# The step from attention to gate-up: transposing the stream raw in the last attention pass, gathering it in three groups, and applying the LayerNorm when the tiles come back

**Profiler page.** One profiled execution on the slowest core, in us unless ns is written; L12 is line 12 of the kernel. 1 busy time (PEld: TensorE's weight loads), 2 busy tenths in 40 slices (PEclk: granted clock), 3 DMA queues, 4 the chain that ended last, 5 costly groups with the idle time before them and its releaser, 6 DMA issues.

```text
span 779.4 us, 13345 instructions
## 1 busy us (share of the span) xinstructions
PE 618.1 (79%) x4489; PEld 355.9 (46%) x4489; DVE 611.3 (78%) x1101; ACT 364.3 (47%) x475; POOL 319.8 (41%) x331
## 2 busy tenths in 40 slices
PE   0540287798989898652899999999999639999997
PEld 0530163455555555442455555555555325555453
DVE  0799887688888898887578878878886588888882
ACT  0583277899999998941211121122112114343431
POOL 6567502455655655431312111111210056677761
PEclk9785589999999999985899999999999959999999
DMA  5864741122222222155300000000000001111112
GB/s 155 344 235 164 248 138 31 46 87 74 68 77 68 80 66 74 33 169 164 108 1 1 0 0 0 0 0 0 1 28 0 1 0 44 66 55 54 55 56 81
DMA packets 35832, 55.99 MB, mean 72 GB/s; under 512 B 6240, under 2 KB 20576, under 8 KB 35280
## 3 DMA queue, kind: packets, MB, share of 16 engines
q1 hardware_dynamic: 31648, 37.19, 14.9%
q0 software_dynamic: 4144, 18.29, 6.8%
HBM read 30.94 MB, written 18.22 MB: 63 GB/s over the span
## 4 chain that ended last, share of the span: by engine, by line
PE 35%; DVE 31%; issue 13%; ACT 9%; DMA 5%; POOL 4%; SPq 1%; DVEq 1%; POOLq 0%; ACTq 0%
PE PS L953 20%; PE PS L1007 9%; DVE H L1410 4%; ACT H L1134 3%; DVE mixed L1384 2%; DVE XG L1724 2%; DMA w_gu<-in_w_gu_t,idx_in 2%; DVE XG L1725 2%; POOL w_down L496 1%; PE PS L994 1%; DVE w_gu L1338 1%; DVE H L1311 1%; DVE H L1403 1%; DVE XG L1307 1%; POOL H L534 1%
## 5 line engine op out<-in xcount | busy, mean ns | idle before, releaser
L953 PE MATMUL PS<-w_gu,mixed 128*128 128x464 f16 (+1 forms) x1152 | 229.8, 359 | 5.4 <-DVE mixed L1610 4.6
L953 PEld LDWEIGHTS PS<-w_gu,mixed 128*128 128x128 f16 x1152 | 112.3, 98 | 114.8 <-issue 8.3
L1007 PE MATMUL PS<-w_down,qa_all 128*128 128x512 f16 (+1 forms) x352 | 105.7, 382 | 3.7 <-DVE mixed L1764 2.5
L542 POOL TENSOR_TENSOR H<-H 128x1024 f16<-128x1024 f32 x32 | 76.5, 2391 | 61.2 <-ACT H L1140 60.6
L1384 DVE TENSOR_REDUCE mixed<-PS 128x2 f32<-128x1024 f32 x64 | 77.9, 1217 | 10.7 <-PE PS L771 5.8
L601 POOL TENSOR_TENSOR qa_all<-qa_all,a_blk 128x512 f32<-128x512 f32 x16 | 16.9, 1057 | 155.8 <-DVE qa_all L1531 155.8
L1215 ACT ACTIVATE mixed<-PS,sc 128x464 f32<-128x464 f32 (+1 forms) x48 | 30.6, 637 | 105.1 <-PE PS L953 105.1
L1134 ACT ACTIVATE H<-PS 128x1024 f32<-128x1024 f32 x64 | 65.7, 1026 | 11.0 <-PE PS L796 10.3
L1140 ACT CAST H<-H 128x1024 f16<-128x1024 f32 x64 | 67.1, 1048 | 1.5
L1617 DVE SCALAR_TENSOR_TENSOR H<-PS,sc,mixed 128x464 f32 (+3 forms) x48 | 33.3, 693 | 43.9 <-ACT mixed L1215 43.7
L815 PEld LDWEIGHTS PS<-mixed,H 128*128 128x128 f16 x1536 | 53.8, 98 | 30.4 <-issue 26.3
(11 more groups left out here) (193 smaller groups left out, 1145.6 us busy)
## 6 DMA issues: line engine op xcount, KB each, us to landing
H<-h_blk SPq DMA_DIRECT2D x192, 32.0 KB, 1.8
wt_scratch<-H SPq DMA_DIRECT2D x10, 512.0 KB, 2.6
H<-in_x SPq DMA_DIRECT2D x16, 256.0 KB, 5.1
qa_all<-in_ctx_in SPq DMA_DIRECT2D x16, 256.0 KB, 2.7
x_scratch<-H SPq DMA_DIRECT2D x16, 256.0 KB, 2.0
xt_scratch<-H SPq DMA_DIRECT2D x16, 256.0 KB, 2.9
xg<-x_scratch SPq DMA_DIRECT2D x16, 256.0 KB, 2.7
out_y<-xg SPq DMA_DIRECT2D x16, 256.0 KB, 2.1
```

The source lines that it names most:

```text
L542: nc.gpsimd.tensor_tensor(p_lo[slot], p32[half], p_hi[slot], ALU.subtract).then_inc(p_lower_ready[half], 1)
L953: last = nc.tensor.matmul(PS[:, 2 * w + slot, 0:w_n], a[u][:, jt * P:(jt + 1) * P], b[:, cc:cc + w_n], start=(k == 0), stop=(k == 3 * NT - 1))
L1007: last = nc.tensor.matmul(PS[:, 6 + u, :], a[u][0:r, it * P:(it + 1) * P], b[0:r, it * N:(it + 1) * N], start=(it == 0 and k == 0), stop=( ...
```

**Starting point.**

| | before |
|---|---|
| time, median of 3 runs | 781.87 us (781.66 to 783.73) |
| the profiled execution, its own time | 781.19 us |
| its span in the trace | 779.4 us |
| PE busy | 618.1 us (79%) |
| DVE busy | 611.3 us (78%) |
| ACT busy | 364.3 us (47%) |
| POOL busy | 319.8 us (41%) |
| mean granted PE clock | 0.922 of full speed |

**Task.**

```python
x = x + tanh(g_xattn) * xattn(layernorm(x), ctx, ctx, ...)     # 32 batches of 64 channels x 512
x = x + tanh(g_ffn) * ffn(layernorm(x), w_gate, w_up, w_down, ri_in, ri_mid)

def layernorm(x):                      # over the last axis, 512
    return (x - mean(x)) / sqrt(var(x) + 1e-5)

def xattn(Q, K, V):                    # per batch
    q, k, v = Wq @ Q + bq, Wk @ K + bk, Wv @ V + bv
    return gamma * (v @ softmax(q.T @ k).T) + V

def ffn(x):                            # x2: 2048 tokens x 512
    g = max(max(abs(x2)) / 2688, 1e-8)         # one number for all the tokens
    A = fp8_block_qdq((x2 / g)[:, ri_in])      # blocks of 16 along the gathered axis,
                                               # the last 128 columns twice (value and rest)
    gate, up = A @ Wg.T * g, A @ Wu.T * g      # 1376 columns each
    h = silu(gate) * up
    ...                                        # h is quantised the same way, then down-projected
```

**Modification.**

- The stream is transposed and stored raw, straight from X: no `normalise_x1` and no `max_x1`. Tiles 0 to 5 go out within the last attention pass, where DVE makes the copies from PSUM; tiles 6 to 11 follow with ACT's copies; tiles 12 to 15 come behind the two first returning tiles on PE and ACT. The transposes use three PSUM banks in turn instead of two.
- `xt_scratch` has three groups instead of two halves: tiles 0 and 1, tiles 2 to 7, tiles 8 to 15, each with its own gathers. Those of the first group are issued within the last pass.
- A returned tile is normalised by ACT in PSUM (`normalise_back`), once per tile, ahead of the block maxima.
- In place of the largest absolute value of each normalised tile, DVE takes the maximum and the minimum of each row of the raw tile (`extremes`), two reduces per tile, in the odd batches of every attention pass; scaling and shifting these ends gives the same largest value.
- The LayerNorm's factors of x1 are made once for 16 tiles after attention, instead of twice for 8, the first of which stood in the last pass.
- The maximum over the partitions goes over a PE transpose and a DVE reduce instead of POOL's all-reduce.
- ACT casts the first quantised tile (`a_hi(0, 0)`) ahead of its step for the second tile.

```diff
--- before.py
+++ after.py
@@ -86,8 +86,9 @@
         return min(P, HID - it * P)
 
     wt_scratch = nc.dram_tensor("wt_scratch", (HID, 2 * N), F32, kind="Internal").ap()
-    HALF = TOK // 2
-    xt_scratch = [nc.dram_tensor(f"xt_scratch{i}", (N, HALF), F32, kind="Internal").ap() for i in range(2)]
+    GROUPS = [0, 2, 8, 16]
+    xt_scratch = [nc.dram_tensor(f"xt_scratch{g}", (N, (hi - lo) * P), F32, kind="Internal").ap()
+                  for g, (lo, hi) in enumerate(zip(GROUPS, GROUPS[1:]))]
...
 
+        A_TOPS = PS[:, 2, 0:P]
+
+        def x1_bank(t):
+            return PS[:, (6, 0, 1)[(t - 2) % 3] if t >= 2 else 6, :]
...
             load_ctx(0, 0)
@@ -449,12 +455,15 @@
             load_ctx(1, 0)
             passes_ahead(sp, attention_pass)
             for t in range(TILES):
-                if t == E:
+                if t == 2:
+                    store_x1(PAIRS - 2, 1)
+                if t == E + 4:
                     store_x1(PAIRS - 1, 0)
                     store_x1(PAIRS - 1, 1)
-                sp.wait_ge(x1_staged, t + 1)
-                half, c = divmod(t * P, HALF)
-                sp.dma_start(xt_scratch[half].rearrange("(a p) t -> p a t", p=P)[:, :, c:c + P],
+                g = max(k for k in range(3) if GROUPS[k] <= t)
+                c = (t - GROUPS[g]) * P
+                sp.wait_ge(x1_staged[t // E], t % E + 1)
+                sp.dma_start(xt_scratch[g].rearrange("(a p) t -> p a t", p=P)[:, :, c:c + P],
                              xts[t % 4].rearrange("p (a t) -> p a t", a=NT)).then_inc(x1t_stored[t % 4], 16)
             sp.wait_ge(x1_stored, TILES * 16)
...
@@ -535,6 +544,15 @@
                                         bass.IndirectOffsetOnAxis(ap=idx_mid[0:r, it:it + 1], axis=0)).then_inc(gu_regathered, 16)
             pool.wait_ge(ln_scales, 1)
 
+            def gather_group(g):
+                lo, hi = GROUPS[g], GROUPS[g + 1]
+                for i in range(min(4, hi)):
+                    pool.wait_ge(x1t_stored[i], (hi - i + 3) // 4 * 16)
+                for jt in range(NT):
+                    pool.indirect_dma_start(XG[:, jt * TOK + lo * P:jt * TOK + hi * P], None, xt_scratch[g],
+                                            bass.IndirectOffsetOnAxis(ap=idx_in[:, jt:jt + 1],
+                                                                      axis=0)).then_inc(x_gathered[g], 16)
+
             def p_lower(ii, n, half):
...
                     if n % 2 == 1 and a1 <= ahead:
                         residual_base(i1, u1)
+                    if ahead == 0 and n == 2:
+                        gather_group(0)
 
             split_max(0, 0)
             split_max(0, 1)
             residual_base(0, 0)
             passes_ahead(pool, attention_pass)
 
-            def gather_half(half):
-                for i in range(4):
-                    pool.wait_ge(x1t_stored[i], (half + 1) * PAIRS // 4 * 16)
-                for jt in range(NT):
-                    c = jt * TOK + half * HALF
-                    pool.indirect_dma_start(XG[:, c:c + HALF], None, xt_scratch[half],
-                                            bass.IndirectOffsetOnAxis(ap=idx_in[:, jt:jt + 1],
-                                                                      axis=0)).then_inc(x_gathered[half], 16)
-
-            gather_half(0)
-            pool.wait_ge(a_max_rows, 1)
-            nc.gpsimd.partition_all_reduce(A_MAX, sc[:, 25:26], P, RMAX).then_inc(a_max_all, 1)
-            pool.wait_ge(x1_transposed, TILES)
+            gather_group(1)
+            pool.wait_ge(q_projected, TILES)
             xg_v = XG[:, :].rearrange("p (a t) -> p a t", a=NT)
...
             add_outliers(0, 0)
+            pool.wait_ge(x_gathered[1], NT * 16)
             copy_out(1, 0)
             gate_up_tile(0, 0, 2)
-            gather_half(1)
+            gather_group(2)
             gate_up_tile(0, 1, 2)
-            pool.wait_ge(x_gathered[1], NT * 16)
+            pool.wait_ge(x_gathered[2], NT * 16)
...
@@ -841,7 +853,11 @@
                     more1 = n < 3 or ahead >= 1
                     if more2:
                         scores(i2b, n2, 0)
+                    if ahead == 0 and n == 0:
+                        x1_transpose(0)
                     scores_less_max(ii, n, 0)
+                    if ahead == 0 and n >= 2:
+                        x1_transpose(3 * n - 3)
                     if b == 0 and a2 <= ahead:
                         project_q(i2, u2)
                     if not (first and n == 0):
@@ -856,6 +872,8 @@
                     if more2:
                         scores(i2b, n2, 1)
                     scores_less_max(ii, n, 1)
+                    if ahead == 0 and n >= 2:
+                        x1_transpose(3 * n - 2)
                     if b == 0 and a2 <= ahead:
                         project_k(i2, u2)
                     if b == 1:
@@ -865,19 +883,26 @@
                             out_transpose(ip, up, g + 2 if more1 else g + 1)
                     if not (first and n == 0):
                         product_v(ipb, np_, 1)
-                    if ahead == 0 and n >= 2:
-                        x1_transpose(2 * n - 4)
-                        x1_transpose(2 * n - 3)
+                    if ahead == 0 and n < 2:
+                        x1_transpose(1 + n)
+                    if ahead == 0 and n == 2:
+                        x1_transpose(5)
 
             def x1_transpose(t):
 
-                pe.wait_ge(x1_normalised, t + 1)
-                if t >= 2:
-                    pe.wait_ge(x1_staged, t - 1)
-                else:
+                pe.wait_ge(x1_ready[t % 2], t // 2 + 1)
+                if t <= 2:
+                    pe.wait_ge(v_upper_ready, TILES if t == 2 else TILES - 1)
+                    pe.wait_ge(v_lower_ready, TILES if t == 2 else TILES - 1)
+                if t in (1, 2):
+                    pe.wait_ge(x1_staged[0], t)
+                elif t in (3, 4):
                     pe.wait_ge(maxima_ready[1], 4 * PAIRS)
+                elif t >= 5:
+                    pe.wait_ge(x1_staged[(t - 3) // E], (t - 3) % E + 1)
                 for nt in range(NT):
-                    last = nc.tensor.transpose(PS[:, t % 2, nt * P:(nt + 1) * P], xn[t % 2][:, nt * P:(nt + 1) * P], ident[:, :])
+                    last = nc.tensor.transpose(x1_bank(t)[:, nt * P:(nt + 1) * P], X[:, t * N + nt * P:t * N + (nt + 1) * P],
+                                               ident[:, :])
                 last.then_inc(x1_transposed, 1)
 
 
@@ -906,18 +931,13 @@
             pe.wait_ge(w_lower, 3 * IT)
             passes_ahead(pe, attention_pass)
             product_v(PAIRS - 1, 3, 0)
-            x1_transpose(4)
+            x1_transpose(E)
             product_v(PAIRS - 1, 3, 1)
-            x1_transpose(5)
+            x1_transpose(E + 1)
             pe.wait_ge(x1_ready[0], PAIRS)
             out_transpose(PAIRS - 1, 1, PAIRS * 4)
-
-
-            for t in range(6, TILES):
-                x1_transpose(t)
-
-
-            pe.wait_ge(x1_staged, TILES)
+            x1_transpose(E + 2)
+            x1_transpose(E + 3)
 
             def gathered_back(ii, u):
                 since(pe, gathered_out[u], ii)
@@ -970,7 +990,12 @@
                     gate_up(ii, u, 2)
 
             gathered_back(0, 0)
+            pe.wait_ge(a_max_rows, 1)
+            nc.tensor.transpose(A_TOPS, sc[:, 25:26].broadcast_to([P, P]), ident[:, :]).then_inc(a_max_all, 1)
             gathered_back(0, 1)
+            for t in range(E + 4, TILES):
+                x1_transpose(t)
+            pe.wait_ge(x1_staged[1], E)
             a_transpose(0, 0)
...
@@ -1161,19 +1186,14 @@
                     if b == 1 and a1 <= ahead:
                         v_upper(i1, u1)
                     p_upper(ii, n, 1)
-                    if ahead == 0:
-                        if n == 0:
-                            sqrt_var(2, 0, E)
-                        if n >= 2:
-                            x1_out(2 * n - 4)
-                            x1_out(2 * n - 3)
 
             def x1_out(t):
 
                 act.wait_ge(x1_transposed, t + 1)
-                if t >= 4:
-                    act.wait_ge(x1t_stored[t % 4], t // 4 * 16)
-                nc.scalar.copy(xts[t % 4], PS[:, t % 2, :]).then_inc(x1_staged, 1)
+                act.wait_ge(x1t_stored[t % 4], t // 4 * 16)
+                if t == E - 2:
+                    act.wait_ge(x1_staged[0], t)
+                nc.scalar.copy(xts[t % 4], x1_bank(t)).then_inc(x1_staged[t // E], 1)
 
             act.wait_ge(constants_set, 11)
             act.wait_ge(ln_scales, 1)
@@ -1195,12 +1215,25 @@
             residual_start(0, 0)
             passes_ahead(act, attention_pass)
 
-            for t in range(4, E):
+            x1_out(E - 2)
+            x1_out(E - 1)
+            nc.scalar.activation(ln_a[:, 0:1], rstd[:, 0:1], ACT.Sqrt)
+            for t in range(E, E + 4):
                 x1_out(t)
-            sqrt_var(3, E, TILES)
...
```

(176 more changed lines are left out.)

**After the run.** Change in run time: -1.7%.

| | before | after |
|---|---|---|
| time, median of 4 runs | 782.29 us (781.66 to 783.73) | 769.30 us (767.50 to 769.57) |
| ratio, with its 95% interval | | 0.9827 (0.9806 to 0.9847) |
| span of the profiled execution | 779.4 us | 767.6 us |
| DVE busy | 611.3 us | 615.8 us |
| ACT busy | 364.3 us | 369.4 us |

The kernel is 13.0 us faster; the forecast was 16 us, 766 us with a range of 760 to 773. Both kernels do about the same work (DVE is even 4.5 us busier); what went is waiting between attention and gate-up.

The account below looks back on a forecast made before the run. It took a serial chain from the last attention residual to the first gate-up matmul to bound the kernel. Terms: 13.5 + 3 + 1 - 1.5 = 16 us less, so 766 us, 760 to 773 in 8 cases of 10.

Parts of the forecast that it names:

- serial chain: From the last attention residual (340.6 us) to the first gate-up matmul (374.0 us): this chain binds the kernel, no engine is full.
- Block scaling: Behind the last residual: scaling starts some 6.5 us after it instead of 20.0, about 13.5 us less.
- The last pass: Last attention pass: factor chain and table loads leave ACT and DVE, normalise and maximum shrink; an estimated 3 us less.
- The swap on ACT: Between attention and gate-up: the swapped order of ACT's steps gives about 1 us.
- transfers and staging: Stores of tiles 8 to 11 share DMA with the second gather, tiles 12 to 15 staged first: 1.5 us lost.
- the two reduces: Steady attention passes: their 1.28 us fit into DVE's wait of 1.41 us ahead of v_lower, so nothing is charged.
- The strongest way to the other side: Odd batches: the reduces overrun DVE's wait, 14 times 1.3 = 18 us lost, with the gain 784 us.
- Gate-up: The matmuls behind the chain: bound by PE, and stays as it is.

**Why the prediction was right, and which of its terms were off.**

**The main cause.** The kernel is 13.0 us faster because the first tile can be scaled 6.3 us behind the last attention residual instead of 20.0 us; in the traces this stretch shrank by 13.8 us, and every other stretch changed by 1.1 us or less. PE's granted clock was alike, 0.60 from the last residual to the first gate-up matmul and 0.97 behind it in both. In the kernel before three things ended there almost together: the row maxima with the maximum over the partitions (all-reduce at 358.2 us), the landing of an eight-tile gather (17.2 us behind the residual where PE waited for it alone), and the transposes of sixteen outgoing tiles ahead of the first returning one (358.7 us). Taking one away gave next to nothing: with maxima over 16 of 512 columns the kernel before took 781.6 us, against 783.4 us for the kernel before measured beside it; with the first tile returned ahead of the last four outgoing ones 784.7 us; with short maxima, the first tile returned ahead of the last two outgoing ones and the all-reduce moved off GpSimd 782.7 us against 784.4 us (0.9981, interval 0.9955 to 1.0008), as the eight-tile gather still landed 16.3 us behind the residual. The change removes all of them at once. Undone one at a time in the changed kernel (769.3 us), its parts weigh very differently. With the extremes taken behind attention instead of in the odd batches the gain was gone (784.6 us, 1.0023 of the kernel before, against 0.9827). Two gather groups instead of three, the first issued behind attention, took 772.0 us, 6.3 us above the kernel with three groups and the first one's gathers issued at that place. The all-reduce back on GpSimd (0.983) and the return behind tiles 12 to 15 (0.9847) can't be told from the change by their times; in their traces the first gate-up matmul stood 2.4 and 1.1 us later behind the residual.

**The end is a serial chain from the last residual to the first gate-up matmul.** Right: no other stretch got shorter by more than 0.1 us. Only it is three chains side by side, where the prediction read one and part of a second.

**Block scaling comes 6.5 us behind the residual instead of 20.0, 13.5 us less.** Right: 6.25 us and 13.8 us. The row maxima were ready 4.4 us behind it, as forecast (4.5). What the prediction had no reason for was the gap of 2.6 us in the kernel before between the row maxima and the all-reduce. It is not the reduce, which takes 0.38 us, but the start of it: 8.4 us behind the MODIFY_POOL_CONFIG of 349.8 us, which itself stands behind GpSimd's gather issues. When the row maxima were made ready 7.4 us ahead of it, by taking them over 16 columns, the reduce started no earlier. The term's size came out right because both ends of it were read from the trace.

**The last pass gets 3 us shorter.** Wrong, and the largest miss: from an early mark in attention, ahead of the first changed instruction, to the end of the last residual both kernels take 193.3 us. Half of the reasoning was sound. From one row maximum near the end of the steady passes (286.30 us before, 287.17 us after) to VectorE's last one (319.98 and 318.61 us) the changed kernel is 2.2 us shorter, where the table loads and the factor chain no longer stand (they were not put back alone). From there to the last residual it takes 22.2 us instead of 19.9 us and gives them all back. The prediction counted DVE and ACT and left out GpSimd, whose four gather issues take 5.0 us (327.4 to 332.4 us) and stand ahead of its last subtraction. The first of the last batch's two products waits 2.5 us for that, and behind the wait PE's granted clock was 0.56 (334.64 to 338.03 us) and the second product took 1.53 us instead of 0.90 us. With the four issues moved behind the subtraction this stretch took 19.7 us, and the kernel 765.6 us (0.9804, interval 0.9757 to 0.985, which doesn't tell it from the change's 0.9827; the trace does), where the forecast of 766 us had the change. The sum missed by 3 us and this term by 3 us; the two others missed by 0.3 and 0.6 us, both to the good, and the medians' 13.0 us are themselves 1.2 us more than the 11.8 us between the two profiled executions, so the match is not exact.

**The swap on ACT gives 1 us, transfers and staging take 1.5 us.** That is 0.5 us lost, and it was near: the stretch from scaling to the first matmul is 13.29 us instead of 13.36 us. The gain of the swap is there (DVE's a_lower follows at once, where it had waited 1.26 us), and the cost is ACT's: its step for the first tile stood behind the copies of tiles 12 to 15, so DVE waited 2.14 us for it instead of 0.85 us. With those copies ahead of the return that stretch took 12.0 us. The loss was not one to transfers; the copies ran without a wait for a store.

**In the steady passes the two reduces are free.** Right. DVE went from 21.28 to 23.64 us busy in every 25 us, and the passes kept their length: 138.95 us between two marks with the reduces, 138.98 us in the kernel before and 139.16 us with the reduces taken out of the changed kernel. They fill a wait of 1.41 us that DVE had in each odd batch for ACT's v_upper, of which 0.22 us are left. The strongest way to the other side, 18 us lost because the reduces overrun that wait, did not happen at all.

**Gate-up.** It stays bound by PE, as forecast: the 0.75 us that ACT now spends on each returned tile can't be seen: from the first matmul to the end four kernels without it took 405.4 to 407.1 us and six with it 405.9 to 407.1 us.

**What to carry to other kernels.**

Where several chains end within a microsecond or two of each other, the profile's chain of waits names only one, and a test that shortens one of them measures nothing; read for every input of the first operation behind the stretch when it was ready, and price a change by the latest input that it leaves. Work that must see all the data before anything goes on, as a maximum over all tokens, costs its whole length at the end and nothing if it is spread over waits that an engine has anyway: 28 reduces were worth 16.5 us in one place and none in the other. When something is moved forward, ask on which engine's queue it is issued and what stands behind it there, also on the engine that looks idle: four gather issues ahead of one subtraction cost 2.5 us.

**What the runs showed of the hardware.**

- A partition all-reduce on GpSimd did not start when its queue came to it, and not when its input was ready either. The profile shows a pair of MODIFY_POOL_CONFIG on the queue and then nothing for 5.6 us (78.8 to 84.4 us, the first all-reduce of the kernel before), 8.4 us (349.8 to 358.2 us, its second), 8.8 us (the same with maxima over 16 columns) and 7.4 us in the changed kernel that had it again:

```profile
L589 POOLq MODIFY_POOL_CONFIG  x2: 43/43/43, 349.8 to 349.8; - x2
L589 POOL PARTITION_ALL_REDUCE sc<-sc x1: 377/377/377, 358.2 to 358.2; - x1
```

  Where the row maxima came 13.1 us behind the pair (347.3 and 360.4 us, the kernel before with the first tile returned earlier), the reduce followed them in 0.1 us, so this time passes beside a wait for the input. The DMA share was 0.61 in the 5.6 us, 1.01 in the 8.4 us and 1.04 in the 7.4 us; that the transfers lengthen it was not tried. The Trainium skill, GPSIMD Engine Reference, section "Instruction dispatch", says that the first call of a freshly loaded GpSimd kernel pays a load of code of about 6 us that no profiled instruction shows; the 5.6 us agree, the 7.4 to 8.8 us are more.
- A VectorE subtraction of two SBUF inputs (128x1024) took 2.34 us instead of 1.22 us where GpSimd's own subtraction was running: it began at 333.29 us, GpSimd's ended at 334.54 us, and it ended 1.1 us behind that. An operation on 8 elements a partition beside one of GpSimd took 0.90 us and ended as GpSimd's did:

```profile
332.41 2.13 POOL L560 TENSOR_TENSOR H<-H 128x1024 f16<-128x1024 f32 x1
333.29 2.34 DVE L1450 TENSOR_TENSOR H<-H 128x1024 f16<-128x1024 f32 x1
...
353.94 1.06 POOL L610 TENSOR_TENSOR qa_all<-qa_all,a_blk 128x512 f32<-128x512 f32 x1 [11.45 <-DVE qa_all L1574]
354.12 0.90 DVE L1585 TENSOR_TENSOR qa_all<-qa_all,a_blk 128x8 f32<-128x8 f32 x1
```

  The longer subtraction held nothing up here: it ended at 335.63 us, and PE was at its transposes until 336.50 us and went on without a wait. The Trainium skill, SBUF — State Buffer, section "Who interferes with whom", says that a VectorE instruction with two SBUF inputs contends with a GpSimd instruction that reads SBUF; these rows agree.
- The eight-tile gather, four transfers of 512 KB, landed 7.8, 8.1 and 9.1 us after the start of its last issue in the three kernels where PE waited for it, while stores of 256 KB shared the transfers.
- PE's granted clock fell behind a wait of 2.5 us: it was 1.00 from 328 to 332 us, PE was busy for 0.13 us of the next 2.6 us, and from 336.5 to 338.1 us it was 0.50, the lower of its two levels (1.2 and 2.4 GHz). 24 products of the same shape took 1.53 us there and 0.90 us at the upper level.
